# Gate, feed-forward, both norms and the experts in one block, by lots of four tiles

### Which function is being tuned?

```python
gate = jax.nn.sigmoid(h_local @ wl.T + h_attn @ wg.T)
h = gate * h_local + (1.0 - gate) * h_attn
ff = jax.nn.relu(h @ ff1_w.T + ff1_b) @ ff2_w.T + ff2_b
x = x + _layer_norm(h + ff, ln2_g, ln2_b)
...
x_ = _layernorm(x, axis=-1)[None]              # input of the experts
w = jax.nn.softmax(jnp.mean(x_, axis=0) @ Wr + br, axis=-1)   # B = 1: 8 shares per node
h = jax.nn.relu(_bn(jnp.einsum('bfd,edh->bfeh', x_, W1) + b1, g1, be1, m1, v1))
h = jax.nn.relu(_bn(jnp.einsum('bfeh,ehk->bfek', h, W2) + b2, g2, be2, m2, v2))
y = jnp.einsum('bfeh,ehd->bfed', h, Wo) + bo
out = x + jnp.einsum('bfed,fe->bfd', y, w)
```

### What was edited?

The gate and feed-forward stage, the turns, the norms, the addition and the experts stage become one block, `tail_stage`, without barriers inside. All go by lots of four tiles and are written out without loops. In round c each engine works on the gates of lot c+1, the feed-forward of lot c and the experts of lot c-1. The feed-forward's second product has r as its stationary side and yields rows, as the experts' third one does; h is added in the same bank by a product with the identity, and the 50 turns of VT are dropped. The gates share two banks with the experts' first product, the feed-forward's halves share two with the second, and its rows share two with the third; the turns of the normed rows use the router's and the shares' banks. The shift of the norm is added to X once, ahead of the rounds. The normed, turned rows go into the lot's part of HLT, which the experts read in place of a copy by GpSimd. The expert weights are asked for right behind the gate's weights. The arithmetic per node is the same. The diff, with the removed functions left out (they stand above):

```diff
+def tail_stage(nc, st, C, A, HLT, HAT, X, weights, out):
+    LOT = 4 * P
+    lots = [(s, min(LOT, ROWS - s)) for s in range(0, ROWS, LOT)]
+    LOTS = len(lots)
...
+    b2_wide = st.sb("b2_wide", [P, KT, P])
+    gain_row, shift_row, b2_row = st.sb("gain_row", [P, DIM]), st.sb("shift_row", [P, DIM]), st.sb("b2_row", [P, DIM])
...
             def gates(c):
+                s, n = lots[c]
+                if c >= 3:
+                    pe.wait_ge(out1, (c - 2) * EXPERTS)
+                elif c:
+                    pe.wait_ge(asked, c)
                 for m in range(KT):
+                    for i, (w, src) in enumerate(((wl, HLT), (wg, HAT))):
                         for k in range(KT):
+                            ins = pe.matmul(p1[m][:, 0:n], w[:, k, m * P:(m + 1) * P], src[:, k, s:s + n], start=(i + k == 0), stop=(i == 1 and k == KT - 1))
                 ins.then_inc(gated, 1)
 
...
+            def hidden_half(c, half):
+                s, n = lots[c]
+                if half:
+                    pe.wait_ge(relued, 2 * c + 1)
+                else:
+                    pe.wait_ge(mixed, c + 1)
+                    if c >= 2:
+                        pe.wait_ge(out2, (c - 1) * EXPERTS)
+                    elif c:
+                        pe.wait_ge(relued, 2 * c)
+                for m in range(KT):
                     for k in range(KT):
+                        to = half * KT + m
+                        ins = pe.matmul(p2[m][:, 0:n], f1[:, k, to * P:(to + 1) * P], h[:, c % 2, k, 0:n], start=(k == 0), stop=(k == KT - 1))
                 ins.then_inc(hidden, 1)
+
+            def outward(c):
+                if c >= 2:
+                    pe.wait_ge(added, (c - 1) * (EXPERTS + 1))
+                elif c:
+                    pe.wait_ge(taken, c)
+                else:
+                    pe.wait_ge(taken_row, 1)
+                for t in range(tiles_of(c)):
+                    for k in range(KT):
+                        pe.matmul(y_ps[t // 2][:, t % 2, k * P:(k + 1) * P], h[:, c % 2, k, t * P:(t + 1) * P], C["ident"][:], start=(t % 2 + k == 0), stop=False)
+                pe.wait_ge(relued, 2 * c + 2)
+                for t in range(tiles_of(c)):
                     for k in range(2 * KT):
+                        ins = pe.matmul(y_ps[t // 2][:, t % 2, :], r[:, k, t * P:(t + 1) * P], f2[:, k, :], start=False, stop=(k == 2 * KT - 1 and (t % 2 == 1 or t == tiles_of(c) - 1)))
                 ins.then_inc(made, 1)
...
+            def turn_rows(c):
+                pe.wait_ge(normed, c + 1)
+                if c:
+                    pe.wait_ge(share_out, c)
+                for t in range(tiles_of(c)):
+                    for k in range(KT):
+                        ins = pe.transpose(turn_ps[t // 2][:, k, t % 2, :], rows[:, c % 2, t, k * P:(k + 1) * P], C["ident"][:])
+                ins.then_inc(turned, 1)
+
+            def experts(q):
+                s, n = lots[q]
+                tiles = n // P
                 e0 = q * EXPERTS
+                if q == 0:
+                    pe.wait_ge(small, 16 * 13)
+                    pe.wait_ge(brought, 16 * 3)
+                pe.wait_ge(placed, q + 1)
                 for t in range(tiles):
                     for k in range(KT):
+                        ins = pe.matmul(r_ps[:, t, :], HLT[:, k, s + t * P:s + (t + 1) * P], wr[:, k, :], start=(k == 0), stop=(k == KT - 1))
                 ins.then_inc(routed, 1)
 
                 def first(e):
                     if e:
...
                     third(e)
+            pe.wait_ge(b2_wide_made, 1)
+            for k in range(KT):
+                ins = pe.matmul(y_ps[0][:, 0, k * P:(k + 1) * P], b2_wide[:, k, :], C["ident"][:], start=True, stop=True)
+            ins.then_inc(b2_turned, 1)
+            for c in rounds:
+                if real(c + 1):
+                    gates(c + 1)
+                if real(c):
+                    hidden_half(c, 0)
+                if real(c - 1):
+                    turn_rows(c - 1)
+                if real(c):
+                    hidden_half(c, 1)
+                    outward(c)
+                if real(c - 1):
+                    experts(c - 1)
 
         @block.scalar
         def _(act):
...
+            def relu_half(c, half):
+                n = lots[c][1]
+                act.wait_ge(hidden, 2 * c + half + 1)
+                for m in range(KT):
+                    to = half * KT + m
+                    ins = act.activation(r[:, to, 0:n], p2[m][:, 0:n], ACT.Relu, bias=b1[:, to:to + 1])
+                ins.then_inc(relued, 1)
+
+            def far(c):
+                n = lots[c][1]
+                act.wait_ge(gated, c + 1)
+                if c:
+                    act.wait_ge(mixed, c)
+                for m in range(KT):
+                    ins = act.activation(gate[:, m, 0:n], p1[m][:, 0:n], ACT.Abs)
+                ins.then_inc(read, 1)
+
+            def logs(c):
+                n = lots[c][1]
+                act.wait_ge(read, c + 1)
+                act.activation(gate[:, :, 0:n], gate[:, :, 0:n], ACT.Exp, scale=-1.0).then_inc(opened, 1)
+                act.wait_ge(opened, 2 * c + 1)
+                act.activation(gate[:, :, 0:n], gate[:, :, 0:n], ACT.Ln, bias=C["ones"][:, 0:1]).then_inc(exped, 1)
+
+            def open_gate(c):
+                n = lots[c][1]
+                act.wait_ge(asked, c + 1)
+                act.activation(gate[:, :, 0:n], gate[:, :, 0:n], ACT.Exp).then_inc(opened, 1)
+
+            def root(c, norm):
+                tiles = tiles_of(c)
+                act.wait_ge(means, 2 * c + norm + 1)
+                act.activation(std[:, 0:tiles], mv[:, 0:tiles, 1], ACT.Sqrt, bias=C["eps5"][:]).then_inc(roots, 1)
+
+            def place(c):
+                s, n = lots[c]
+                act.wait_ge(turned, c + 1)
+                for i in range(-(-n // (2 * P))):
+                    tiles = min(2, n // P - 2 * i)
+                    at = slice(s + 2 * i * P, s + (2 * i + tiles) * P)
+                    ins = act.activation(HLT[:, :, at], turn_ps[i][:, :, 0:tiles, :].rearrange("p k t n -> p k (t n)"), ACT.Copy)
+                ins.then_inc(placed, 1)
...
+            for c in rounds:
+                if real(c + 1):
+                    far(c + 1)
+                if real(c):
+                    relu_half(c, 0)
+                if real(c - 1):
+                    place(c - 1)
+                if real(c):
+                    relu_half(c, 1)
+                if real(c + 1):
+                    logs(c + 1)
+                    open_gate(c + 1)
+                if c == -1:
+                    act.wait_ge(folded, 1)
+                    act.activation(scale[:], scale[:], ACT.Sqrt).then_inc(sqrts, 1)
+                if c == 0:
+                    act.wait_ge(folded, 2)
+                if real(c - 1):
+                    q = c - 1
+                    act.wait_ge(shifted, q + 1)
+                    act.activation(share[:, q % 2, 0:tiles_of(q), :], share[:, q % 2, 0:tiles_of(q), :], ACT.Exp).then_inc(powered, 1)
+                    relu(made1, out1, p1, h1, 0, q, 0)
+                    relu(made1, out1, p1, h1, 0, q, 1)
+                if real(c):
+                    root(c, 0)
+                if real(c - 1):
+                    relu(made2, out2, p2, h2, 1, q, 0)
+                if real(c) and c == 0:
+                    root(c, 1)
+                if real(c - 1):
+                    for e in range(EXPERTS):
+                        if e == 2 and real(c):
+                            root(c, 1)
+                        if e + 2 < EXPERTS:
+                            relu(made1, out1, p1, h1, 0, q, e + 2)
+                        if e + 1 < EXPERTS:
+                            relu(made2, out2, p2, h2, 1, q, e + 1)
 
         @block.vector
         def _(v):
             step = st.steps(v, chain)
...
+            def apart(c):
+                s, n = lots[c]
+                step.did(v.tensor_tensor(dif[:, :, 0:n], HLT[:, :, s:s + n], HAT[:, :, s:s + n], ALU.subtract))
+
+            def ask(c):
+                n = lots[c][1]
+                v.wait_ge(exped, c + 1)
+                for m in range(KT):
+                    ins = v.scalar_tensor_tensor(gate[:, m, 0:n], p1[m][:, 0:n], 0.0, gate[:, m, 0:n], ALU.min, ALU.subtract)
+                ins.then_inc(asked, 1)
+
+            def mix(c):
+                s, n = lots[c]
+                v.wait_ge(opened, 2 * c + 2)
+                step.wait()
+                step(v.tensor_tensor(dif[:, :, 0:n], dif[:, :, 0:n], gate[:, :, 0:n], ALU.mult))
+                v.tensor_tensor(h[:, c % 2, :, 0:n], dif[:, :, 0:n], HAT[:, :, s:s + n], ALU.add).then_inc(mixed, 1)
...
+            def measure(c, src):
+                for t in range(tiles_of(c)):
+                    step.did(v.bn_stats(raw[:, t, :], src(t)))
+                step.wait()
+                for t in range(tiles_of(c)):
+                    ins = v.bn_aggr(mv[:, t, :], raw[:, t, :])
```

(220 more changed lines are left out.)

144 lines of the change are left out of this document (24 added, 120 removed).

### What does the profiler show before the change?

How to read it: one execution, slowest core, us unless ns; L and a number is a source line. 1 busy time by engine, 2 the same in 40 slices (tenths; PEclk the granted TensorE clock), 3 DMA queues, 4 the chain that set the end, 5 groups by cost and what they waited for, 6 DMA issues and landing times. The chain is left out here.

```text
span 3070.1 us, 26571 instructions
## 1 busy us (share of the span) xinstructions
PE 1673.7 (55%) x5719; PEld 928.0 (30%) x5719; DVE 1942.2 (63%) x4079; ACT 1341.0 (44%) x4254; POOL 1083.1 (35%) x1056
## 2 busy tenths in 40 slices
PE   4200000012978536644666666651169379999998
PEld 4200000011666412221122222230035245555556
DVE  7978677768653338787999999977533531111112
ACT  3079888852210224444666666651245122222223
POOL 1767777732000567674444444413300000000000
PEclk9555555556987768865556666656589689999999
DMA  4256766631000656566766776542600200000000
GB/s 122 61 186 232 241 215 213 221 135 41 0 15 2 192 160 203 197 206 238 223 199 214 229 228 204 186 138 79 214 21 0 87 1 7 7 1 7 7 7 8
DMA packets 175985, 379.89 MB, mean 124 GB/s; under 512 B 36102, under 2 KB 94117, under 8 KB 162406
## 3 DMA queue, kind: packets, MB, share of 16 engines
q1 hardware_dynamic: 129446, 252.51, 24.0%
q0 software_dynamic: 46400, 125.94, 14.4%
HBM read 224.11 MB, written 154.24 MB: 123 GB/s over the span
## 5 line engine op out<-in xcount | busy, mean ns | idle before, releaser
L551 POOL DMA_INDIRECT later_got<-table_d,src_idx x416 | 478.9, 1151 | 402.7 <-ACT later_bank L572 253.6
L1191 PE MATMUL later_bank<-later_arena,ident 128*128 128x512 f32 (+1 forms) x448 | 366.1, 918 | 219.3 <-DVE later_arena L1390 219.1
L551 POOL DMA_INDIRECT first_got<-table_d,src_idx x416 | 403.0, 969 | 186.6 <-issue 121.8
L572 ACT ACTIVATE first_bank<-first_got,first_weight 128x65 f32<-128x65 f32 x1648 | 401.8, 299 | 74.1 <-DVE first_run L649 73.8
L2330 DVE SCALAR_TENSOR_TENSOR X<-experts_y_ps,experts_share,X 128x256 f32 (+1 forms) x200 | 83.5, 477 | 392.8 <-PE experts_y_ps L2242 392.8
L572 ACT ACTIVATE later_bank<-later_got,later_weight 128x65 f32<-128x65 f32 x1216 | 306.3, 299 | 1.9 <-DVE later_run L649 1.9
L2279 ACT ACTIVATE experts_h<-experts_p,experts_shift,experts_scale 128x512 f32<-128x512 f32 (+1 forms) x224 | 151.9, 728 | 354.9 <-PE experts_p L2225 233.8
L2203 POOL COPY experts_xt<-HLT 128x512 f32 (+2 forms) x14 | 7.5, 568 | 736.8 <-DVEq L2336 463.2
L1191 PEld LDWEIGHTS later_bank<-later_arena,ident 128*128 128x128 f32 x448 | 104.2, 283 | 462.1 <-DVE later_arena L1390 452.9
L1262 ACT ACTIVATE later_bank<-later_DT,later_a 128x512 f32<-128x512 f32 (+1 forms) x224 | 144.3, 644 | 226.3 <-DVE later_arena L1368 219.8
L1368 DVE TENSOR_TENSOR_SCAN later_arena<-later_bank,later_end,later_arena 128x512 f32<-128x512 f32 (+1 forms) x192 | 219.0, 1141 | 0.2 <-issue 0.2
(11 more groups left out here) (428 smaller groups left out, 3240.3 us busy)
## 6 DMA issues: line engine op xcount, KB each, us to landing
sums_d<-first_run SPq DMA_DIRECT2D x52, 1056.0 KB, 4.4
sums_d<-later_run SPq DMA_DIRECT2D x52, 1056.0 KB, 5.3
later_rows<-bc_d SPq DMA_DIRECT2D x192, 256.0 KB, 5.2
first_got<-table_d,src_idx POOLq DMA_INDIRECT x416, 3.0
later_got<-table_d,src_idx POOLq DMA_INDIRECT x416, 5.0
expert_w<-in_L_ffn_W SPq DMA_DIRECT2D x2, 2048.0 KB
table_d<-first_out_rows SPq DMA_DIRECT2D x25, 132.0 KB, 1.7
table_d<-begin_out_rows SPq DMA_DIRECT2D x25, 132.0 KB, 1.9
```

The lines of the kernel that those rows point to most:

```text
L551: pool.indirect_dma_start(self.got[:, slot, u, :], None, self.D["table"], bass.IndirectOffsetOnAxis(self.C["src_idx"][:, col:col + 1], 0)) ...
L572: ins = act.activation(self.lanes[n % self.LANES][:, cells], self.got[:, g % self.RING, u, cells], ACT.Copy, scale=self.weight[:, g % 2, h ...
L1191: pe.matmul(self.y_ps[m][:, 0:W], C["ident"][:], self.seen[:, i % self.DEEP, 0:W], start=False, stop=s == STATES - 1).then_inc(self.sums, 1)
```

### How long did it take before?

| | |
|---|---|
| time, median of 3 runs | 3074.37 us |
| profiled execution: its time, its span | 3072.17 us, 3070.1 us |
| busy over the span: TensorE, VectorE, ScalarE, GpSimd | 55%, 63%, 44%, 35% |
| first gate product | at 2254 us |
| last product of the feed-forward ends | at about 2402 us |
| first router product of the experts | at 2480 us |
| 2240 to 2280 us: TensorE busy, granted clock | 19.84 us of 40, 0.74 |
| 2400 to 2440 us: the same | 9.24 us of 40, 0.65 |
| 2440 to 2480 us: the same | 9.42 us of 40, 0.59 |
| 2480 to 2484 and 2484 to 2490 us: granted clock | 0.50 and 0.77 |
| 2520 to 2560 us: the same | 40.00 us of 40, 1.00 |
| 2680 to 2840 us: TensorE, VectorE, ScalarE busy | 156.27, 27.96, 43.51 us of 160 |

### What did the forecast say?

TensorE was taken to set the pace from the first gate product to the end, except between feed-forward and experts. 78 - 23 - 15 + 3 gave 43 us less: 3031 us, 8 times in 10 between 3012 and 3050.

### Faster or slower?

The kernel after takes 3003.22 us (median of 4 runs, 3002.08 to 3005.55), the kernel before 3074.61 us beside it (median of 4 runs). The span of the profiled execution goes from 3070.1 to 3000.8 us, 69.3 us less. All but 0.1 us of it lies behind the first gate product, which starts at 2254.03 us before and at 2253.89 us after, and from there to the end 816.1 us become 746.9.

What follows compares the result with a forecast made beforehand.

Steps and rivals of the forecast that it cites:

- The main cause: Block between feed-forward and experts: VectorE's norms run beside another lot's products, so 78 us leave the path.
- TensorE's own work: Fused block: row turns about 7 us, h by identity 14 against 7.32, second product 2 more; takes back 23 us.
- New waits: Fused rounds: shared banks about 1 us in each of 7, lot 0's norms some 7, short last lot; together 15 us.
- The experts' own waits: Head of each lot in the experts' part: TensorE's waits, 12.5 us in all, stay.
- 3 us for their start: Experts' first 10 us: granted clocks of 0.50 and 0.77 cost 3 us before and won't after the change.
- The rival to the forecast: Fused rounds: shared banks and fixed engine order stall TensorE 12 us in each of seven, 84 us; 3100 us; slower 0.04.

### Why was the prediction right in its direction and too small?

**The main cause: right.** In round c the changed kernel runs the feed-forward and norms of lot c beside the experts of lot c-1. The gain was forecast as the stretch between feed-forward and experts leaving the path, because VectorE's norms would run beside another lot's products. It does: 78.3 us stood between the last feed-forward product and the first router product before, and TensorE's wait for the norms went from 52.0 us to 4.8 us. The lag of one lot is what takes the norms off the path. With the lag taken away and the fused block kept, the kernel took 3131.27 us against 3003.22, and TensorE waited 81.1 us for the normed rows. With 45 us of VectorE work added (each mean and variance measured three times) and the lag kept, the span grew by 7 us, all in the one round that has no experts beside it. Not all of the 78.3 us hang on the lag: 16.7 us were turns, and 9.3 us were two waits at the stage boundaries (2.67 us ahead of the first turns, 6.67 us ahead of the router), which went with the boundaries. No run takes the boundaries away alone.

**TensorE's own work, turns of rows, h by identity and the longer second product, "takes back 23 us": too large by 6.** The step took the price of a turn from a group that had run partly at a low granted clock: 50 turns in 7.32 us, with a clock of 0.54 in their first 3.4 us. In settled rounds at a clock of 1.00 the turns of the rows cost 0.87 us for eight (5.4 us in all), the products with the identity 1.79 us for eight (11.2 us, forecast 14), and the second product as good as nothing more (43.2 us for 43.0), 16.8 us together.

**New waits, "together 15 us": right in kind, 12 us measured.** Round 1 waits for the norms of lot 0, the only ones with no experts beside them, 6.7 us with the slower products behind it, where 7 were forecast; of the feed-forward's two halves, which share banks, the second waits 0.48 us in a settled round (2 to 5), where about 1 us was forecast, and 1.36 us in round 0.

**What the sum left out: 8 us of waits inside the old gate and feed-forward stage.** The prediction took the stage's end as a given. But its last two chunks had no gates left to cover ScalarE's reads, so TensorE stood 2.64 us twice, and the second product between them took 6.94 us in place of 5.37 at a fallen clock (0.56 from 2381.3 to 2384.8 us); another 0.91 us stood near the stage's start. In the fused block other lots' products stand there.

**The experts' own waits, forecast to stay, and 3 us for their start: the step that failed most, by 9 us.** The start gave its 3.4 us. But the waits did not stay: the forecast took 12.5 us of them as fixed, and 10.1 were left. The six full lots gave 1.9 us more because two waits in each fell, the one near its head from 1.72 to 1.54 us and the one ahead of its last row-yielding product from 2.01 to 1.84 us, and 6.8 us, for which the sum had no term, because the granted clock no longer fell behind that second wait (0.79 and then 0.60 over such a product before; 5.38 us in four of six lots before, 3.69 us in all six after). This needs no overlap: the experts stage of the kernel before, written out without its loop and without a second semaphore step after each wait, went from 590.1 to 580.8 us with everything else in its place, and the kernel after with those steps put back grew from 3003.22 us (ratio 0.9772) to 3015.40 us (ratio 0.9818), with slow stretches in three lots and a slower last lot. Why a wait of 2.01 us cost clock in some lots and not in others stays open.

**The rival to the forecast, a chain over shared banks that stalls TensorE 12 us in each round:** this did not come. A stall of that size stands only in the kernel without its lag (11.6 to 12.4 us in each of its five middle lots, and a time above that of the kernel before), and there TensorE waits for the lot's own norms. With the lag, the work of a lot on VectorE fits beside 91 us of expert products: in round 1 VectorE was busy 27.2 of those 91 us.

Behind the long wait TensorE started at the lower of its two clock levels, 1.2 of 2.4 GHz: in the trace of the kernel before the granted clock is 0.50 from 2464 to 2468 us, behind 52 us without a product, and 0.86 over the next 6 us, in which it turned tiles. The Trainium skill, "TensorE: Matmul & The Clock Gate", Part 1, says that the default state is throttled and activity releases the throttle; the trace agrees, with these two numbers.

### What carries over to other kernels?

When a matrix engine stands idle between two stages for another engine's row-wise work, a lag of one lot in one fused block hides that work; check first that the lot's chain fits beside the products of the lot before, and count what the first round still exposes. Size the moved products by their start-to-start time at the full granted clock, and look for waits at the end of the stage that is being dissolved as well as in the gap behind it. A wait of two microseconds that returns in each lot is worth shortening by even a tenth, if the clock in the rows falls behind it.

### What did the runs show of the hardware beyond what was expected?

- Behind waits of 2.01 us ahead of a lot's last row-yielding product, TensorE's granted clock fell in four of six lots of the kernel before and in three of six of the kernel after with the extra steps back, each time 1.69 us lost on 3.69. Behind waits of 1.84 us at the same place that product took 3.69 us in all six lots, in each of four kernels: the kernel after, the one with more VectorE work, the one without the lag and the kernel before with plain waits. Why it falls in some lots and not in others was not tried.
- A second semaphore step after each wait, on three engines, with the sums counted by a step of their own, lengthened two waits of each full lot by 0.17 to 0.18 us (1.54 to 1.72 and 1.84 to 2.01 us). Which step counts was not separated.
- Turns alone raised the clock: after 52 us without a product, 50 turns from 2463.92 us on ran at 0.50 up to 2468 us and at 0.86 from 2468 to 2474 us; in the turns of the norm before, the clock was 0.68 from 2231 to 2236 us and 1.00 from 2236 to 2241 us. The Trainium skill, "TensorE: Matmul & The Clock Gate", Part 4, says that the full rate does not engage for turns, which do not count as busy in the same way. The measurement decides: these float32 turns did bring it.
